# Two Mamba layers with an adaptive norm: the modulated input is made ahead of both layers

### What is the reference?

```
mod = (silu(c) @ wmod).reshape(8, 6, 1, 512)
sa, ca, ga, sb, cb, gb = mod[:, 0], ..., mod[:, 5]
ga = sign(ga) * max(|ga|, 0.25)                    # gb alike
h = layernorm(x) * (1 + ca) + sa
for i in range(2):
    h = mamba2(layernorm(h) * ln_w[i] + ln_b[i], ...) + h
x = x + ga * h
h = layernorm(x) * (1 + cb) + sb
x = x + gb * channel_mix(h)
```

### Which lines change?

`modulation` becomes `prologue`. It makes the six vectors as before, and streams all of x through SBUF, a sequence of 1024 rows at a time in four buffers: SyncE loads two halves of 1 MB, VectorE makes the statistics of its eight row tiles, GpSimd 1/sqrt(var + eps) and the offset, ScalarE normalises in place, VectorE multiplies by the scale vector (spread over the partitions by a product of TensorE, read from PSUM), GpSimd adds the shift vector (copied to SBUF by ScalarE), and SyncE stores the rows to a new DRAM tensor, `h0_scratch`. Layer 0 then takes its input and its residual from there, and its program is that of layer 1: one round of statistics, no `modulate`, no `store_modulated`, no `load_mod`. Layer 1 and the channel mix are unchanged. The diff, cut to its core:

```diff
+def prologue(nc, sems, x, h, cT, wmod, cst, mod_dram, cols_dram, nseq):
...
+    NT = 8
+    T = NT * P
+    BUF = 4
+    PART = 4
...
+        rows = sb("rows", [P, BUF, NT, DM])
+        shift = sb("shift", [P, 2, DM])
...
+            def load(b):
+                sp.wait_ge(s_store[b % BUF], 16 * (NT // PART) * (b // BUF))
+                for k in range(NT // PART):
+                    sp.dma_start(rows[:, b % BUF, k * PART:(k + 1) * PART, :],
+                                 x[part(b, k), :].rearrange("(t p) d -> p t d", p=P)).then_inc(s_load[b % BUF], 16)
+
+            def store(b):
+                for k in range(NT // PART):
+                    sp.wait_ge(s_add, NT * b + (k + 1) * PART)
+                    sp.dma_start(h[part(b, k), :].rearrange("(t p) d -> p t d", p=P),
+                                 rows[:, b % BUF, k * PART:(k + 1) * PART, :]).then_inc(s_store[b % BUF], 16)
+
+            sp.dma_start(c_sb[:], cT).then_inc(s_c, 16)
+            sp.dma_start(w_sb[:, :, 0:2 * DM], wmod[:, :, 0:2 * DM]).then_inc(s_w2, 16)
+            load(0)
+            sp.dma_start(small[:], cst[:, K_ID:NCST]).then_inc(s_id, 16)
+            load(1)
+            sp.dma_start(w_sb[:, :, 2 * DM:], wmod[:, :, 2 * DM:]).then_inc(s_w4, 16)
+            load(2)
+            load(3)
+            for b in range(nseq):
+                store(b)
+                if b + BUF < nseq:
+                    load(b + BUF)
...
+                sp.wait_ge(s_store[k], 16 * (NT // PART) * (nseq // BUF))
...
+            def spread(b):
+                if b >= 2:
+                    pe.wait_ge(s_mul, NT * (b - 1))
+                    pe.wait_ge(s_shift, b - 1)
+                nc.tensor.matmul(ps_scale[:, b % 2, :], pick[:, b, :], mod_sb[:, 1, :], start=True, stop=True)
+                nc.tensor.matmul(ps[:, b % 2, :], pick[:, b, :], mod_sb[:, 0, :], start=True, stop=True
+                                 ).then_inc(s_spread, 1)
...
+            pe.wait_ge(s_w2, 16)
+            product(0)
+            product(1).then_inc(s_mod2, 1)
+            pe.wait_ge(s_pick, 1)
+            pe.wait_ge(s_first, 2)
+            spread(0)
+            spread(1)
+            pe.wait_ge(s_w4, 16)
+            for n in range(2, 5):
+                product(n)
+            product(5).then_inc(s_mod4, 1)
+            for b in range(2, nseq):
+                spread(b)
+                if b == 3:
+                    pe.wait_ge(s_post, 3)
+                    for k in range(2 * KD):
+                        d = (k % KD) * P
+                        last = nc.tensor.transpose(ps[:, 2, k * nseq:(k + 1) * nseq], mod_sb[:, 3 + k // KD, d:d + P],
+                                                   ident[0:nseq, 0:nseq])
+                    last.then_inc(s_turned, 1)
+
...
+            def normalise(b):
+                act.wait_ge(s_offset, b + 1)
+                for t in range(NT):
+                    row = rows[:, b % BUF, t, :]
+                    nc.scalar.activation(row, row, ACT.Identity, bias=offset[:, b % 2, t:t + 1],
+                                         scale=rstd[:, b % 2, t:t + 1]).then_inc(s_norm, 1)
+
+            def keep_shift(b):
+                act.wait_ge(s_spread, b + 1)
+                act.wait_ge(s_add, max(NT * (b - 1), 0))
+                nc.scalar.copy(shift[:, b % 2, :], ps[:, b % 2, :]).then_inc(s_shift, 1)
...
+            normalise(0)
+            keep_shift(0)
+            for b in range(1, nseq):
+                normalise(b)
+                keep_shift(b)
...
+            def row_stats(b):
+                dve.wait_ge(s_load[b % BUF], 16 * (NT // PART) * (b // BUF + 1))
+                dve.wait_ge(s_mv, NT * b)
+                for t in range(NT):
+                    nc.vector.bn_stats(stats[:, t, :], rows[:, b % BUF, t, :]).then_inc(s_bn, 1)
+                dve.wait_ge(s_offset, max(b - 1, 0))
+                dve.wait_ge(s_bn, NT * (b + 1))
+                nc.vector.memset(spare[:], 0.0)
+                for t in range(NT):
+                    nc.vector.bn_aggr(mv[:, b % 2, t, :], stats[:, t, :]).then_inc(s_mv, 1)
+
+            def scale(b):
+                dve.wait_ge(s_spread, b + 1)
+                for t in range(NT):
+                    row = rows[:, b % BUF, t, :]
+                    dve.wait_ge(s_norm, NT * b + t + 1)
+                    nc.vector.tensor_tensor(row, row, ps_scale[:, b % 2, :], ALU.mult).then_inc(s_mul, 1)
+
+            def first_terms():
+                dve.wait_ge(s_mod2, 1)
+                nc.vector.tensor_copy(mod_sb[:, 0, :], ps[0:nseq, 0, :]).then_inc(s_first, 1)
+                nc.vector.tensor_scalar_add(mod_sb[:, 1, :], ps[0:nseq, 1, :], 1.0).then_inc(s_first, 1)
+
+            def other_terms():
+                dve.wait_ge(s_mod4, 1)
+                nc.vector.tensor_copy(mod_sb[:, 2:6, :], ps[0:nseq, 2:6, :]).then_inc(s_rest, 1)
+                dve.wait_ge(s_rest, 1)
+                nc.vector.tensor_scalar_add(mod_sb[:, 4, :], mod_sb[:, 4, :], 1.0).then_inc(s_post, 1)
...
+            dve.wait_ge(s_id, 16)
+            nc.vector.tensor_copy(pick[:], ident[0:nseq, 0:nseq].unsqueeze(2).broadcast_to([nseq, nseq, P])
+                                  ).then_inc(s_pick, 1)
+            row_stats(0)
+            first_terms()
+            row_stats(1)
+            for b in range(nseq):
+                scale(b)
+                if b + 2 < nseq:
+                    row_stats(b + 2)
+                if b == 2:
+                    other_terms()
...
+            def inv_std(b):
+                k = b % 2
...
+                pool.wait_ge(s_mv, NT * (b + 1))
+                pool.wait_ge(s_norm, max(NT * (b - 1), 0))
+                nc.gpsimd.tensor_tensor(rstd[:, k], mv[:, k, :, 1], eps, ALU.add).then_inc(s_var, 1)
+                pool.wait_ge(s_var, b + 1)
+                nc.gpsimd.tensor_tensor(rstd[:, k], rstd[:, k], half, ALU.pow).then_inc(s_rstd, 1)
+                pool.wait_ge(s_rstd, b + 1)
+                nc.gpsimd.tensor_tensor(offset[:, k], mv[:, k, :, 0], rstd[:, k], ALU.mult).then_inc(s_off, 1)
+                pool.wait_ge(s_off, b + 1)
+                nc.gpsimd.tensor_tensor(offset[:, k], offset[:, k], minus, ALU.mult).then_inc(s_offset, 1)
+
+            def add_shift(b):
+                pool.wait_ge(s_shift, b + 1)
+                for t in range(NT):
+                    row = rows[:, b % BUF, t, :]
+                    pool.wait_ge(s_mul, NT * b + t + 1)
+                    nc.gpsimd.tensor_tensor(row, row, shift[:, b % 2, :], ALU.add).then_inc(s_add, 1)
...
+            inv_std(0)
+            inv_std(1)
+            for b in range(nseq):
+                add_shift(b)
+                if b + 2 < nseq:
+                    inv_std(b + 2)
...
-        rounds = 2 if first else 1
-
-        def norm_round(i, rnd):
-
-            return 2 * i + rnd if first else i + NB * nseq
...
-            def load_mod(b):
-                sp.wait_ge(s_moda, NB * NPAIR * b)
-                sp.dma_start(mod[:], mod_dram[bass.ds(b, 1), 0:2 * DM].rearrange("o (s d) -> o s d", s=2)
-                             .broadcast_to([P, 2, DM])).then_inc(s_mod, 16)
-
-            def store_modulated(b, s):
-                i = NB * b + s
-                sp.wait_ge(s_moda, NPAIR * (i + 1))
-                sp.dma_start(dst[bass.ds(i * TB, TB), :].rearrange("(t p) d -> p t d", p=P), hn[:]
-                             ).then_inc(s_h0, 16)
...
                 if n2:
-                    if first and s + 2 == NB:
-                        load_mod(b + 1)
                     load(*ahead(b, s, 2))
...
-                    if first and not n2:
-
-
-                        sp.wait_ge(s_h0, 16 * (i + 1))
                     sp.wait_ge(s_store[j], 16 * i)
-                    sp.dma_start(res[:, j], (dst if first else src)[bass.ds(row + j * P, P), :]
+                    sp.dma_start(res[:, j], src[bass.ds(row + j * P, P), :]
                                  ).then_inc(s_res[j], 16)
-                if n2 and first:
-                    store_modulated(*ahead(b, s, 2))
                 for j in range(NPAIR):
...
-            def normalise(b, s, rnd):
-                i = NB * b + s
-                m = norm_round(i, rnd)
-                dve.wait_ge(s_rstd, m + 1)
-                if rnd == 1:
-                    dve.wait_ge(s_h0, 16 * (i + 1))
+            def normalise(b, s):
+                dve.wait_ge(s_rstd, NB * b + s + 1)
                 for t in range(NPAIR):
                     nc.vector.tensor_scalar(hn[:, t, :], hn[:, t, :], mv[:, t, 0:1], rstd[:, t:t + 1],
                                             ALU.subtract, ALU.mult).then_inc(s_norm, 1)
...
                 if n2:
-                    row_stats(*nxt2, 0)
+                    row_stats(*nxt2)
...
                 matrices(b, s, 1, 0)
-                if n2 and first:
-                    normalise(*nxt2, 0)
                 low_g(b, s, 0)
                 if n1:
                     taps(*nxt, 1)
```

(23 more changed lines are left out.)

164 lines of the change are left out of this document (78 added, 86 removed).

### What does the profiler show before the change?

One profiled execution on the slowest core, in us unless ns is written; L12 is line 12 of the kernel. 1 busy time (PEld: TensorE's weight loads), 2 busy tenths in 40 slices (PEclk: granted clock), 3 DMA queues, 4 the chain that ended last, 5 costly groups with the idle time before them and its releaser, 6 DMA issues. The chain is left out here.

```text
span 5132.6 us, 100302 instructions
## 1 busy us (share of the span) xinstructions
PE 4194.3 (82%) x38840; PEld 3728.5 (73%) x38840; DVE 3420.6 (67%) x5239; ACT 2870.1 (56%) x4832; POOL 2110.5 (41%) x1668
## 2 busy tenths in 40 slices
PE   2788888888888888883888888888888888488789
PEld 0677777777777777773888878877788787376667
DVE  2677777777777777764777777777677776355454
ACT  1555555555555555544666665666666665455554
POOL 0344444444444444430333333333333343545454
PEclk6899999999999999986999999999999999799899
DMA  3000101010100101002000000000010000312220
GB/s 128 28 30 34 38 33 38 31 38 34 38 33 26 38 35 36 34 20 80 26 27 26 27 26 28 27 26 26 26 36 26 26 26 18 126 60 81 74 82 35
DMA packets 100740, 208.48 MB, mean 41 GB/s; under 512 B 10872, under 2 KB 11384, under 8 KB 99704
## 3 DMA queue, kind: packets, MB, share of 16 engines
q1 hardware_dynamic: 100224, 201.59, 11.3%
HBM read 134.31 MB, written 67.24 MB: 39 GB/s over the span
## 5 line engine op out<-in xcount | busy, mean ns | idle before, releaser
L384 PE MATMUL l_ring<-l_u_hi,l_wi_lo 128*128 128x256 f32 x4608 | 1320.1, 286 | 93.5 <-ACT l_raw L622 72.9
L384 PE MATMUL l_ring<-l_u_lo,l_wi_hi 128*128 128x256 f32 x4608 | 1302.6, 283 | 0.0
L384 PE MATMUL l_ring<-l_u_hi,l_wi_hi 128*128 128x256 f32 x4608 | 1300.5, 282 | 0.0
L861 DVE SCALAR_TENSOR_TENSOR l_xc<-l_raw,l_prm,l_xc 128x256 f32<-128x256 f32 x1536 | 966.6, 670 | 235.9 <-ACT l_xc L631 217.7
L384 PEld LDWEIGHTS l_ring<-l_u_hi,l_wi_lo 128*128 128x128 f32 x4608 | 883.3, 192 | 118.5 <-ACT l_raw L622 86.4
L384 PEld LDWEIGHTS l_ring<-l_u_lo,l_wi_hi 128*128 128x128 f32 x4608 | 881.8, 191 | 8.4
L384 PEld LDWEIGHTS l_ring<-l_u_hi,l_wi_hi 128*128 128x128 f32 x4608 | 879.7, 191 | 0.0
L1022 POOL TENSOR_TENSOR l_rhs<-l_cum,l_small 32x1024 fp32r<-32x1024 f32 x256 | 490.4, 1916 | 543.6 <-PE l_wide L446 503.2
L1051 POOL TENSOR_TENSOR l_g<-l_g 128x512 f32<-128x512 f32 (+2 forms) x384 | 352.4, 918 | 861.0 <-ACT l_g L692 840.9
L460 PE MATMUL l_wide<-l_xs,l_e 128*64 128x64 f32 x8192 | 320.7, 236 | 297.2 <-DVE l_e L893 297.1
L893 DVE TENSOR_TENSOR l_e<-l_e,l_ps_m 128x1024 f32<-128x1024 f32 x256 | 312.6, 1221 | 372.0 <-ACT l_e L680 368.0
(11 more groups left out here) (146 smaller groups left out, 8497.1 us busy)
## 6 DMA issues: line engine op xcount, KB each, us to landing
l_res<-h_scratch SPq DMA_DIRECT2D x128, 256.0 KB, 3.8
h_scratch<-l_res SPq DMA_DIRECT2D x128, 256.0 KB, 2.1
l_hn<-in_x SPq DMA_DIRECT2D x32, 512.0 KB, 4.1
h_scratch<-l_hn SPq DMA_DIRECT2D x32, 512.0 KB, 2.8
l_hn<-h_scratch SPq DMA_DIRECT2D x32, 512.0 KB, 3.8
f_x<-in_x SPq DMA_DIRECT2D x16, 1024.0 KB, 7.3
f_h<-h_scratch SPq DMA_DIRECT2D x16, 1024.0 KB, 9.3
out<-f_x SPq DMA_DIRECT2D x64, 256.0 KB, 2.0
```

Source lines behind the costliest of these rows:

```text
L384: last = nc.tensor.matmul(out, a, c, start=(k == 0), stop=(k == n - 1))
L861: ins = nc.vector.scalar_tensor_tensor(out=acc, in0=raw[:, k, tap:tap + TB], scalar=prm_sb[:, w:w + 1], in1=acc, op0=ALU.mult, op1=ALU.add)
```

### What were the times without the change?

| | us |
|---|---|
| median of three runs (lowest, highest) | 5140.51 (5129.84, 5142.90) |
| the profiled execution | 5134.48 |
| its span in the profile | 5132.6 |
| TensorE, VectorE, ScalarE, GpSimd busy | 4194.3, 3420.6, 2870.1, 2110.5 |
| mean granted TensorE clock | 0.924 of full |

### Faster or slower?

The edit saved 2.5% of the run time.

The changed kernel takes 5006.93 us (median of 4 runs, 5004.19 to 5010.58) against 5137.51 for the kernel before (4 runs: the three of the table of before and one more, 5129.84 to 5142.9). The ratio is 0.9747, with a 95% interval of 0.973 to 0.9764. The forecast was 5024, within 5004 to 5068. The profiled execution took 5010.58 us with a span of 5008.8.

A forecast was written before the change was run, and what follows sets the result against it. No engine is always full; hand-overs bound the kernel, with layer 0's extra VectorE modulation work on the path. 5134.48 - 194.9 (layer 0) + 78.2 (prologue) = 5017.8 us profiled, plus 6.0 gives 5023.8 median; range 5004 to 5068.

The forecast's parts named there:

- Layer 0 becomes layer 1: Layer 0: without the modulation it lasts as long as layer 1, -194.9 us, bounds 156 to 215.
- lead-in: Layer 0 from its start to its first store: 175.25 us falls to layer 1's 148.83, 26.42 less.
- steady part: Layer 0 from its first store to its end: 168.45 us less, 5.43 per tile over 31 tiles.
- The prologue: Stage ahead of layer 0: GpSimd narrowly sets its pace, layer 0 starts at 134 us, 78.2 later; between 122 and 180.
- The loads hidden behind work: Prologue: each load behind a store's landing is needed two sequences (24 us) later and takes 6, so stays hidden.
- From the profiled execution to the median: Whole kernel: the profiled execution lies 6.0 us under the median, so 5017.8 becomes 5023.8.
- The rule weighed: VectorE instructions with two SBUF inputs and GpSimd's SBUF reads exclude each other; prologue scales (PSUM factor) and bn_stats stay free.
- Collisions: Prologue: 64 scales and 64 adds exclude each other, each add waits 0.65 us, 42 us more: 5066; chance 0.07.
- DMA: Prologue: stores at 187 GB/s hold up the loads on the one queue, 43 us more: 5067; chance 0.06.
- Half the pace: Layer 0 keeps half of its 5.43 us a tile, perhaps from its clock, 84 us more: 5108; chance 0.06.
- the slower end: Layer 0's pace is set by its lower clock, only the lead-in is won: 5192, slower than before; chance 0.03.

The follow-up runs named there:

- GpSimd's products alone: Changed kernel with GpSimd's four 128x512 products per tile put back into layer 0 at their old place, on a private tile: 5162.6 us, ratio 1.0038.
- VectorE's second round alone: Changed kernel with the second round's VectorE statistics and normalise products put back into layer 0, without GpSimd's products: 5041.19 us, ratio 0.981.
- the repeated run: The changed kernel measured once more without any edit, on the chip of another run: 5013.76 us, ratio 0.9758.

### Why was the prediction right?

- *Layer 0 becomes layer 1* (-194.9). It fell by 198.2. The lead-in gave 28.1 (forecast 26.4) and the steady part 170.1 (168.45). The runs also show why: 150.5 us with GpSimd's products alone and 28.7 with VectorE's second round alone. The prediction found 4.4 of the 5.43 us a tile in TensorE's wait and left the other 1.0 unexplained; the longer records at the lower clock are large enough for it (99.5 ns before and 96.6 after, from the earlier trace rows and the window above, some 1.6 us a tile).
- *The prologue* (134 us). 133.14, and by its own steps: first sum at 30.28 (30.9), GpSimd's period 12.26 (12.35) from 44.20 to 56.46, the pow 1.64 (1.6), the last sum's end 128.38 (128.7). Two steps were mis-sized and hardly counted. VectorE's period is 10.3 us (41.59 to 51.88) instead of 11.3, since eight bn_aggr took 0.64 us and eight scales 4.84; `other_terms` with its waits held VectorE 9.1 us (62.17 to 71.23) instead of 7.9.
- *The loads hidden behind work.* Not quite: VectorE waited for the rows of sequence 2 (3.11 us), a term that the forecast did not have. It took back the three us that the faster period had won, so VectorE reached `other_terms` at 62.17 where 62.3 were forecast: the right value by two errors that cancel. GpSimd was held up 1.62 us by it, then 2.78 behind `other_terms`, 4.4 in all for the 4 that were forecast. HBM reads grew by 12.7 MB, not 16.8 (146.97 against 134.31 on the pages), as the eight `load_mod` of 0.5 MB are gone.
- *From the profiled execution to the median.* The forecast added 6.0, as for the kernel before. Of the changed kernel's four runs the profiled one was the longest, 3.65 over their median. Of the 16.9 us between forecast and median, 9.65 are this step, 4.9 are layer 1, which the repeated run showed to be spread, and 3.3 are layer 0; the prologue was 0.9 shorter and the mix 1.9 longer.
- *The rule weighed.* The sentence on the prologue went by the rows of the mix and held: scales at 677 ns beside sums at 1270. Moving one operand from PSUM to SBUF made both longer and the start 23.6 us later. That agrees with the Trainium skill (SBUF — State Buffer, section "SBUF: two separate sides"), by which a VectorE instruction with two SBUF inputs excludes a GpSimd instruction that reads SBUF. The measured loss of 0.37 us a sum is less than a whole product of 0.65, the price that the rival had used, since at least half of the sums met no product.
- *The rivals.* Collisions: not there as built, and there on demand. DMA: the 1 MB stores landed in 7.8 us under load, the stage moved 302 GB/s on average, and from the last sum to layer 0 it took 4.8 us for the 5.3 that were forecast. Half the pace and the slower end both rested on the clock as a cause that stays when the modulation goes. It did not stay, and both directions were seen: 0.93 comes back with GpSimd's products alone, and 0.97 comes to the old program when instructions only change place. Once lowered it has a price of its own, up to 1.7 us a tile.

What the prediction did not see is how the time divided. It took the VectorE work of the second round (2.3 us) and the stretched taps (3.8) as one block of 6.1 us of extra VectorE work, and did not ask what each was worth. The second round was worth 1.0 us a tile and GpSimd's products 5.0. That did not matter for this change, which removes both. It decides which change is to be made: without a streaming prologue and its reads and writes, new places for `modulate` and the second round won as much, and 13.7 us more in the one measurement side by side.

### What carries over to other kernels?

Before work is moved out of a loop, look at what it meets inside it: here a step with no wait on the path cost up to 150.5 us, and the same four instructions a tile cost nothing behind the next `moving`. A group whose mean is far above the same shape elsewhere in the trace (755 against 596 ns, 2.12 against 1.26 us) tells of a meeting, and even the lower mean can hold some (484 ns is the median tap of the changed kernel). Where the work meets nothing can be chosen from the timelines of both engines: where VectorE waits, or where its second operand lies in PSUM. A stage that computes the same as its neighbour without the step in question gave the forecast of what its removal brings, to 3.3 us of 195.

### What was unexpected of the hardware?

Four GpSimd products of 1.26 us, independent of all other work, cost 5.0 us a tile at one place, as much as their own length, and 3.8 of it by longer taps on an engine that never waits for them by a semaphore. Three taps beside them went from 483 to 923 ns each. Beside them about one tap came for each GpSimd instruction: six taps in 8.12 us, 1.35 each, where six alone take 2.72. And a gap of 4% in the granted clock of a stage (0.93 against 0.97), which could be read as a property of the stage, was gone when its waits were.
